# A graph-attention layer: the last three groups of edges in another order

**Profile.** How to read it: one execution, slowest core, us unless ns; L and a number is a source line. 1 busy time by engine, 2 the same in 40 slices (tenths; PEclk the granted TensorE clock), 3 DMA queues, 4 the chain that set the end, 5 groups by cost and what they waited for, 6 DMA issues and landing times.

```text
span 1082.0 us, 32419 instructions
## 1 busy us (share of the span) xinstructions
PE 806.3 (75%) x8178; PEld 682.4 (63%) x8181; DVE 715.1 (66%) x2570; ACT 517.7 (48%) x2350; POOL 764.3 (71%) x824
## 2 busy tenths in 40 slices
PE   5757866857857866867777777877878787886894
PEld 4646655746756755756666666666767666665783
DVE  4885665756756755756756675756657566666897
ACT  3664543635444533544444444545435354544466
POOL 6777777777777777777777777777777777777002
PEclk8958796787877867776867877686777767687998
DMA  8554453443534444443534434444444435344643
GB/s 210 142 136 121 112 135 94 114 116 97 135 94 120 117 103 121 102 128 94 133 98 109 122 101 128 98 124 103 123 109 106 123 96 132 98 121 110 179 108 116
DMA packets 179794, 127.88 MB, mean 118 GB/s; under 512 B 27718, under 2 KB 167014, under 8 KB 179638
## 3 DMA queue, kind: packets, MB, share of 16 engines
q1 hardware_dynamic: 151222, 70.01, 23.2%
q0 software_dynamic: 25248, 54.90, 21.8%
q10 hardware_dynamic: 3168, 1.57, 0.6%
HBM read 119.77 MB, written 6.60 MB: 117 GB/s over the span
## 4 chain that ended last, share of the span: by engine, by line
POOL 34%; issue 27%; PE 19%; DVE 9%; DMA 5%; ACT 3%; POOLq 2%; DVEq 1%; ACTq 0%; SPq 0%
POOL G L493 33%; PE ps_pair L662 11%; DMA G<-node_table,srcT 4%; PE ps_t L606 3%; POOLq L516 2%; DVE rows L1296 2%; PE ps_st L691 1%; ACT ST L869 1%; DVE Sb L1165 1%; POOL rows L504 1%; DVEq L365 1%; DVE acc L1389 1%; DVE halves L1368 1%; PE ps_f L683 0%; DVE acc L1124 0%
## 5 line engine op out<-in xcount | busy, mean ns | idle before, releaser
L493 POOL DMA_INDIRECT G<-node_table,srcT x766 | 726.7, 949 | 233.5 <-issue 225.6
L662 PE MATMUL ps_pair<-rows,S 128*128 128x265 f32 x1632 | 463.1, 451 | 0.0
L662 PEld LDWEIGHTS ps_pair<-rows,S 128*128 128x128 f32 x1632 | 369.7, 230 | 80.1 <-issue 0.2
L869 ACT ACTIVATE ST<-ps_st 128x1024 bf16<-128x1024 bf16 x104 | 105.3, 1017 | 265.1 <-PE ps_st L691 239.1
L606 PE MATMUL ps_t<-nodes,ST 128*128 128x16 bf16 x2496 | 80.4, 190 | 151.6 <-issue 148.2
L1296 DVE TENSOR_TENSOR rows<-G,ps_e 128x128 f32<-128x128 f32 x832 | 171.6, 282 | 25.7 <-ACT ps_e L905 18.4
L882 ACT ACTIVATE el_now<-G 128x8 f32 x832 | 94.3, 201 | 185.1 <-POOLq L486 164.6
L606 PEld LDWEIGHTS ps_t<-nodes,ST 128*128 128x128 bf16 x2496 | 76.1, 103 | 161.4 <-issue 160.7
L1165 DVE TENSOR_TENSOR Sb<-ps_e,dlocT 128x2048 bf16<-128x2048 f32 x52 | 118.8, 2284 | 0.3 <-DVE rows L1158 0.3
L1173 DVE TENSOR_TENSOR acc<-acc,ps_pair 128x265 f32 x104 | 44.8, 431 | 83.6 <-issue 65.0
L876 ACT ACTIVATE nodes<-er_parts 128x24 f32 x832 | 99.6, 233 | 0.0
(11 more groups left out here) (278 smaller groups left out, 841.3 us busy)
## 6 DMA issues: line engine op xcount, KB each, us to landing
rows<-edge_attr SPq DMA_DIRECT2D x832, 64.0 KB
G<-node_table,srcT POOLq DMA_INDIRECT x766
node_table<-acc SPq DMA_DIRECT2D x12, 272.0 KB
out<-acc SPq DMA_DIRECT2D x6, 448.0 KB
G<-x SPq DMA_DIRECT2D x4, 448.0 KB, 6.4
G<-node_table SPq DMA_DIRECT2D x4, 448.0 KB, 7.4
acc<-x ACTq DMA_DIRECT2D x6, 256.0 KB, 7.1
acc<-x SPq DMA_DIRECT2D x6, 256.0 KB, 7.8
```

The costliest lines, as they stand in the source:

```text
L493: nc.gpsimd.indirect_dma_start(out=place, out_offset=None, in_=table, in_offset=bass.IndirectOffsetOnAxis(ap=srcT[:, t:t + 1], axis=0)).th ...
L662: nc.tensor.matmul(o, S[:, r, c, :], rows[:, r, c, 0:ROW], start=c == 0, stop=True, skip_group_check=True).then_inc(columns_summed, 1)
L869: nc.scalar.activation(ST[:, h * (MC // 2):(h + 1) * (MC // 2), :].rearrange("p c n -> p (c n)"), ps_st[h][:, :].bitcast(BF16), ACT.Copy). ...
```

**Old kernel.**

| | us |
|---|---|
| median of three runs | 1087.49 (1085.66 to 1087.72) |
| profiled execution, and its span | 1083.86, 1082.0 |
| TensorE matmuls busy | 806.3 (75%) |
| GpSimd busy | 764.3 (71%) |
| VectorE busy | 715.1 (66%) |
| ScalarE busy | 517.7 (48%) |
| chain that ended last: GpSimd's gathers (line 493) | 33% of the span |
| chain that ended last: issue | 27% |
| chain that ended last: sums (line 662) | 11% |

**Reference program.**

```python
hf = nfeat @ W_fc; h = hf.reshape(N, H, D)
el = einsum('nhd,hd->nh', h, attn_l); er = einsum('nhd,hd->nh', h, attn_r)
e = leaky_relu(el[src] + er[dst], 0.2)
m = segment_max(e, dst); ex = exp(e - m[dst])
a = ex / segment_sum(ex, dst)[dst]
out = segment_sum(a[:, :, None] * h[src], dst).reshape(N, 128) + bias + hf / (indeg + 1)
h_e = segment_sum(efeat @ W_e + b_e, dst) / maximum(indeg, 1)
y = layernorm(x + out + h_e)
```

**Modification.** TensorE reads the bank numbers of macros 49, 50 and 51 at one point, in macro 49. In macro 49 it turns the next one-hots first and does its sums in four quarters with the next macro's steps between them; in macro 50 it turns the one-hots of 51 ahead of the node-to-edge matmuls, and these of macro 51 go ahead of the first turned means. ScalarE takes the exponentials of macro 49 ahead of the `el` copies of macro 50, and the copies of macro 51 wait on the gathers' own semaphores. VectorE does the products of macro 49 in one piece ahead of the running maxima, those of macro 50 in two halves around them, and the scaling of the second batch of means in macro 51 ahead of its exponents.

```diff
--- before.py
+++ after.py
@@ -770,30 +770,41 @@
             turn_S(v, v % RING)
             maxima_to_nodes(v, v % RING)
             sums(u, u % RING, (u // RING + 1) * G16, banks)
-            for u in range(LAST + 1, NM - 2):
+            for u in range(LAST + 1, NM - 3):
                 v = u + 1
                 to_edges(u)
                 banks = bank_values(u)
-                if v == NM - 2:
-                    banks_v = bank_values(v)
                 turn_el(v, v % RING)
                 turn_S(v, v % RING)
                 turn_runs(v)
                 sums(u, u % RING, (u // RING + 1) * G16, banks, slice(0, MC // 2))
                 maxima_to_nodes(v, v % RING)
                 sums(u, u % RING, (u // RING + 1) * G16, banks, slice(MC // 2, MC))
+            u, v = NM - 3, NM - 2
+            to_edges(u)
+            banks = bank_values(u)
+            banks_v = bank_values(v)
+            banks_w = bank_values(NM - 1)
+            turn_S(v, v % RING)
+            sums(u, u % RING, (u // RING + 1) * G16, banks, slice(0, QC))
+            turn_el(v, v % RING)
+            sums(u, u % RING, (u // RING + 1) * G16, banks, slice(QC, 2 * QC))
+            turn_runs(v)
+            sums(u, u % RING, (u // RING + 1) * G16, banks, slice(2 * QC, 3 * QC))
+            maxima_to_nodes(v, v % RING)
+            sums(u, u % RING, (u // RING + 1) * G16, banks, slice(3 * QC, MC))
             u, v, banks = NM - 2, NM - 1, banks_v
+            turn_S(v, v % RING)
             to_edges(u)
-            turn_S(v, v % RING)
             turn_el(v, v % RING)
             sums(u, u % RING, (u // RING + 1) * G16, banks, slice(0, QC))
             turn_runs(v)
             sums(u, u % RING, (u // RING + 1) * G16, banks, slice(QC, 2 * QC))
             maxima_to_nodes(v, v % RING)
             sums(u, u % RING, (u // RING + 1) * G16, banks, slice(2 * QC, MC))
+            banks = banks_w
+            to_edges(v)
             turn_means(0)
-            banks = bank_values(v)
-            to_edges(v)
             clear(fin_banks[0])
             edge_sums(v, v % RING, (v // RING + 1) * G16, banks)
             node_sums(v, v % RING, banks)
@@ -875,9 +886,13 @@
                 for c in range(MC):
                     nc.scalar.activation(nodes3[:, :, H:2 * H, c], er_parts[:, :, bass.ds(ks[c] * H, H)], ACT.Copy).then_inc(er_staged, 1)
 
-            def take_el(m, r):
+            def take_el(m, r, direct=False):
                 gs = columns(ENG.Activation, gtab, m, MC, GMAX)
-                act.wait_ge(quarters_landed, act.value_load(dtab[0:1, bass.ds(m, 1)], min_val=1, max_val=NQ))
+                if direct:
+                    for n in range(GQ):
+                        act.wait_ge(rows_gathered[n], 16 * sum(t // GQ % GQ == n for t in range(ET)))
+                else:
+                    act.wait_ge(quarters_landed, act.value_load(dtab[0:1, bass.ds(m, 1)], min_val=1, max_val=NQ))
                 for c in range(MC):
                     last = nc.scalar.activation(el_now[:, r, c, :], G[:, bass.ds(gs[c] + D, H)], ACT.Copy)
                 last.then_inc(el_taken, 1)
@@ -973,7 +988,7 @@
                 for j in range(RING):
                     slot(i * RING + (1 + j), (1 + j) % RING, j, True, True)
             slot(LAST, LAST % RING, (LAST + 1) % RING, True, True)
-            for u in range(LAST + 1, NM - 1):
+            for u in range(LAST + 1, NM - 3):
                 v = u + 1
                 stage_er(u)
                 take_el(v, v % RING)
@@ -984,9 +999,31 @@
                 place_ST(v, 0)
                 place_ST(v, 1)
                 masks(v)
-                if v < NM - 1:
-                    starts(v + 1)
+                starts(v + 1)
                 widen(v, v % RING)
+            u, v = NM - 3, NM - 2
+            stage_er(u)
+            act.wait_ge(fac_exponent_ready, u + 1)
+            nc.scalar.activation(fac[:, :], fd[:, :], ACT.Exp).then_inc(fac_ready, 1)
+            weights(u, u % RING)
+            place_ST(v, 0)
+            take_el(v, v % RING)
+            place_starts(v)
+            place_ST(v, 1)
+            masks(v)
+            starts(v + 1)
+            widen(v, v % RING)
+            u, v = NM - 2, NM - 1
+            stage_er(u)
+            take_el(v, v % RING, direct=True)
+            act.wait_ge(fac_exponent_ready, u + 1)
+            nc.scalar.activation(fac[:, :], fd[:, :], ACT.Exp).then_inc(fac_ready, 1)
+            place_starts(v)
+            weights(u, u % RING)
+            place_ST(v, 0)
+            place_ST(v, 1)
+            masks(v)
+            widen(v, v % RING)
             stage_er(NM - 1)
             act.wait_ge(fac_exponent_ready, NM)
             nc.scalar.activation(fac[:, :], fd[:, :], ACT.Exp).then_inc(fac_ready, 1)
@@ -1406,30 +1443,38 @@
                 if u == NM - 1:
                     gs = columns(ENG.DVE, gtab, u, MC, GMAX)
                     head_scales(0, FIRST_TILES)
+                    mean_edges(1)
                 exponents_at(u, u % RING, soft)
                 exponents_sloped(soft)
                 exponents_below(soft)
                 exponents_clipped(soft)
                 if u < NM - 1:
                     gs = columns(ENG.DVE, gtab, u, MC, GMAX)
-                if u < NM - 2:
+                if u < NM - 3:
                     rescale(u, soft, k0, True)
                     run_maxima(u + 1)
                     products(u, u % RING, gs, slice(0, MC // 2))
                     run_parts(u + 1)
                     products(u, u % RING, gs, slice(MC // 2, MC))
+                    build(u + 2, u % RING)
+                elif u == NM - 3:
+                    rescale(u, soft, k0, True)
+                    products(u, u % RING, gs)
+                    build(u + 2, u % RING)
+                    run_maxima(u + 1)
+                    run_parts(u + 1)
+                elif u == NM - 2:
+                    rescale(u, soft, k0, True)
+                    products(u, u % RING, gs, slice(0, MC // 2))
+                    run_maxima(u + 1)
+                    products(u, u % RING, gs, slice(MC // 2, MC))
+                    run_parts(u + 1)
+                    node_scales(0, FIRST_TILES)
+                    mean_edges(0)
                 else:
                     rescale(u, soft, k0, True)
                     products(u, u % RING, gs)
-                    if u < NM - 1:
-                        run_maxima(u + 1)
-                        node_scales(0, FIRST_TILES)
-                        mean_edges(0)
-                        run_parts(u + 1)
-                        mean_edges(1)
                 assert soft.n == SOFT, soft.n
-                if u + 2 < NM:
-                    build(u + 2, u % RING)
 
             node_scales(FIRST_TILES, EARLY)
             attended(0)
```

**Forecast.** The prediction took a chain through TensorE, idle on back-to-back bank-number loads, to bound the end of the edge pass. It summed +4.0 +1.1 -1.0 +1.1 to about +5.2 us, giving 1092.7 us, range 1088.8 to 1096.

**After the run.** Slower: a run takes 0.68% more time than it did.

| | before | after |
|---|---|---|
| median of four runs, us | 1086.87 (1085.66 to 1087.72) | 1094.47 (1090.93 to 1096.99) |
| profiled execution, us | 1083.86 | 1090.93 |
| span of the profile, us | 1082.0 | 1089.1 |
| VectorE busy, us | 715.1 | 715.1 |
| ScalarE busy, us | 517.7 | 518.7 |

The kernel became slower: the ratio is 1.0068, with a 95% interval of 1.0037 to 1.0100. The work of VectorE and ScalarE is what it was; what grew is waiting. The two profiled executions are 7.07 us apart, and they can be laid side by side, as macro 49's node-to-edge matmuls start at 986.58 us in the one and at 986.60 in the other.

What follows compares the result with a forecast made beforehand.

Steps and rivals of the forecast that it cites:

- third load of bank numbers: Macro 49, TensorE: macro 51's load, expected about 4.05 us, makes TensorE resume at 999.65, 4.0 us later.
- The early exponentials: Macro 49: exponentials and so VectorE's products freed about 3 us earlier; they already ended before TensorE could resume.
- The mis-sized term: TensorE up to the next node-to-edge matmuls: same 12 us plus the turn of macro 51's one-hots, 1.05 us.
- The gain that was given back: Macro 51's load leaves its old place, -1.0 us; second scaling of means on VectorE, +1.1, so most is not kept.
- The strongest way to the other side: Three loads in macro 49 take 1.37 us each: TensorE resumes at 991.6, time about 1083 us; chance of faster 0.09.

**Why the prediction was nearly right, and which term was mis-sized.**

**The main cause.** The third load of bank numbers in macro 49 costs about 4 us, because TensorE's own sequencer does it while TensorE stands idle. Added alone to the kernel before, it took the time from 1086.34 to 1090.98 us, a ratio of 1.0037 (1.0022 to 1.0051). With the three loads cut from 4.04 to 1.36 us each and all else of the change kept, the kernel took 1086.50. The prediction read two loads of 4.03 and 4.07 us in the trace of before, put a third behind them and had TensorE resume 4.0 us later; it resumed 4.2 us later.

**The early exponentials.** The prediction said that they come about 3 us earlier and are of no use, as the loads end later. They came 4.06 us earlier (989.48 against 993.54), the products 6.0 us earlier, and TensorE's sums opened 3.5 us later all the same.

**The mis-sized term.** The prediction had the new order cost 1.1 us up to macro 50's node-to-edge matmuls, as TensorE's work grows by the turn of macro 51's one-hots (1.05 us). It cost 2.32 us: from TensorE's resumption to those matmuls took 11.84 us before and 14.16 after. And the added work is not what set it, since TensorE finished that turn and then waited 0.55 us for VectorE's node parts. What set it is the place of the maxima matmuls, behind three quarters of macro 49's sums and no longer behind half of them: they start 6.96 us after the resumption before (1002.64 less 995.68) and 9.46 after (1009.36 less 999.90), and VectorE's chain of small steps begins only then. In three variants of the changed kernel (third load put back, scaling of means put back, short loads), all with the new order, that stretch took 13.67 us, and in the old order with the third load alone added, so with a long idle stretch too, 12.23; so 1.8 of the 2.3 us are the order. About 0.5 goes with a longer stretch at the low clock in that one trace: behind the idle stretch the granted clock was 0.50 for 5.7 us there, and for 4.2, 3.5 and 3.3 us in the three variants. Neither the maxima nor the copies named next were moved alone, so how the 1.8 us split within the order is read from the timeline.

**A step that was left out.** The prediction did not price that the new order takes ScalarE's `el` copies of macro 50 out of the idle stretch: they ended at 993.53 us before, ahead of TensorE's resumption, and end 4.9 us after it in the changed kernel and in all three variants. In the variants TensorE turns this `el` at once behind them, 4.96 or 4.97 us after the resumption, and waits for it in two, 0.22 and 0.29 us; in the changed kernel it comes to it only at 5.63 us, so there the copies do not hold it.

**The gain that was given back.** The prediction took 1.0 us back for macro 51's load, and 1.1 us away for the second scaling of means, which VectorE now does between macro 50's sums and macro 51's exponents. The net was +0.52 us, not +0.1: from the adding of macro 50's sums to the first merge 17.46 us became 17.98. With the scaling alone put back in the changed kernel that stretch took 16.98, so the scaling costs 1.0 us there; with the load alone moved in the kernel before it took 16.99, so the load's going is worth 0.47 and not 1.03, since VectorE became the later one.

**The sum.** The forecast was +5.2 us (its terms unrounded, 3.97 + 1.05 - 1.03 + 1.09, give 5.1) and the traces show 4.20 + 2.32 + 0.04 + 0.52 = +7.08; the median went up by 7.6, to 1094.47 us, inside the forecast range of 1088.8 to 1096.

**The strongest way to the other side** was three loads of 1.37 us each, with 1083 us. Made so, TensorE resumed 5.27 us after the start of macro 49's node-to-edge matmuls, where 991.6 less 986.6 is 5.0; but the time was 1086.50, as that sentence left out what the new orders cost.

**What to carry to other kernels.**

Idle time of an engine put down to "issue" is worth a look at its sequencer: reads of tables into registers stand there as instructions with a duration, in order, and gathering several at one point adds them up unless the engine has queued work to cover them. Here two took 8.1 us and left TensorE idle for 7.56, three took 12.1 and left it idle for 11.75, and one made while macro 50's sums ran took 4.07 and left it idle for 1.03. Making a producer earlier is worth nothing while its consumer is held by something else; price the consumer's own queue first. When steps are put between quarters of a long job, count the step from which the longest chain on another engine starts, not the work of the engine itself.

**What the runs showed of the hardware that was not expected.**

A load of 17 numbers took either about 1.37 us or about 4.04 us, on the same engine from the same table. In the trace of before the short ones are those of macros 4, 8, 12 and so on to 48, twelve in all, at 141.8, 216.6 and so on to 972.0 us; the first load of all, macro 0's, took 1.56 us, and the other 39 took 4.03 to 4.07. Rows of 17 words are 68 bytes apart, so if the table itself starts at a multiple of 16 bytes, every fourth row does; with the last three rows copied to places 128 bytes apart all three took 1.36 us. That fits a start at a multiple of 16 bytes as what makes a load short; other distances were not tried. The Trainium skill's page "Runtime: NRT & Kernel Launch" (Instruction fetch mechanics) gives register loads from HBM about 200 ns per register even in bulk. These loads read a table in SBUF: the long ones come near that figure, 4.04 / 17 = 0.238 us, the short ones, 1.36 / 17 = 0.080 us, do not, and for such tables the measurement decides.

TensorE's clock is low behind the idle stretch. Windows of the kernel after (window, us, busy times, granted clock, DMA share, GB/s; the busy times are of TensorE's matmuls and weight loads, VectorE, ScalarE and GpSimd):

```profile
988.20:999.80 11.60, 0.00 (x0) 0.00 (x0) 7.01 (x24) 0.52 (x2) 8.76 (x10) 0.66 0.32 82
999.90:1005.60 5.70, 5.70 (x27) 4.75 (x28) 0.00 (x0) 2.83 (x17) 1.52 (x2) 0.50 0.20 41
1005.60:1011.30 5.70, 5.70 (x70) 4.95 (x69) 1.93 (x8) 5.44 (x23) 0.00 (x0) 1.00 0.33 94
```

The same windows of the kernel before:

```profile
988.20:995.60 7.40, 0.00 (x0) 0.00 (x0) 1.43 (x6) 2.42 (x19) 5.57 (x7) 0.59 0.41 105
995.70:999.70 4.00, 4.00 (x24) 3.59 (x25) 2.87 (x14) 2.68 (x6) 2.96 (x4) 0.50 0.25 57
999.70:1003.70 4.00, 4.00 (x56) 3.46 (x55) 3.81 (x10) 3.72 (x18) 1.89 (x2) 0.98 0.39 87
```

TensorE comes out of the idle stretch at half its clock (1.2 GHz), for 5.7 us after and 4.0 before, and then has the full one (2.4 GHz). The Trainium skill's "TensorE: Matmul & The Clock Gate" (What's actually happening) says that idleness throttles the array and activity releases it, and these rows agree. That the longer idle stretch brings the longer low clock is not shown: with the scaling of means put back the idle stretch was 11.74 us as well, and the granted clock behind it was 0.50 for 3.5 us (1003.0 to 1006.5); with short loads it was 0.50 for 3.3 us behind 3.72 us of idleness. Between two traces the low clock goes with about 1 us: macro 50's sums also open at half clock, for 3.2 us in the kernel after and for 5.6 with macro 51's load back in its old place, and from macro 50's node-to-edge matmuls to the adding of its sums, with the same steps up to there, it took 16.23 and 17.30 us.
